# Causal mask for the row maxima: from VectorE's fused add-and-maximum to a TensorE product into PSUM

### What does this kernel compute?

```python
# first attention: B, T, D = 2, 1024, 128; 16 heads
scores = jnp.einsum('bhqd,bhkd->bhqk', q, k) / jnp.sqrt(jnp.float32(dh))
causal = jnp.triu(jnp.ones((T, T), dtype=bool), k=1)
scores = jnp.where(causal[None, None], jnp.float32(-1000000000.0), scores)
attn = jax.nn.softmax(scores, axis=-1)
out = jnp.einsum('bhqk,bhkd->bhqd', attn, v)
...
# second attention: no mask
attn = jnp.einsum("bhnd,bhmd->bhnm", q, k) * (1.0 / np.sqrt(DK))
attn = jax.nn.softmax(attn, axis=-1)
y = jnp.einsum("bhnm,bhmd->bhnd", attn, v)
```

### What does the change do?

On the diagonal TensorE runs a second product into the last 128 columns of each half's bank, a bf16 identity by a bf16 mask, which adds 0 or -1e30 to the scores. VectorE then takes a plain maximum of every unit. The tile `masked_scores` is gone, the f32 mask shrinks from 512 to 128 columns, and GpSimd makes a bf16 copy of it.

```diff
-    m["mask"] = sb("mask", [P, CH])
+    m["mask"] = sb("mask", [P, P])
...
-    masked_scores = sb("masked_scores", [P, MASKED_BUFS, CH])
+    maskb = sb("maskb", [P, P], BF16)
...
         nc.gpsimd.tensor_copy(identb[:], ident[:]).then_inc(identb_set, 1)
+
+        pool.wait_ge(m["mask_set"], 1)
+        nc.gpsimd.tensor_copy(maskb[:], m["mask"][:]).then_inc(identb_set, 1)
...
-                nc.tensor.matmul(bank(key)[:, 0:w],
+                mm = nc.tensor.matmul(bank(key)[:, 0:w],
                                  qm[rows, n % SLOTS, qb // QPC, pair, qb % QPC * P:qb % QPC * P + P],
                                  km[rows, n % SLOTS, pair, ck * CH:ck * CH + w],
-                                 start=True, stop=True).then_inc(made(key)[0], 1)
+                                 start=True, stop=not diag)
+                if not diag:
+                    mm.then_inc(made(key)[0], 1)
+            for half in range(2):
+                key = ("unit", u, half)
+                if diag:
+                    mm = nc.tensor.matmul(bank(key)[:, w - P:w], identb[:], maskb[:], start=False, stop=True)
+                    mm.then_inc(made(key)[0], 1)
...
-        pe.wait_ge(identb_set, 1)
+        pe.wait_ge(identb_set, 2)
...
-                scores = bank(key)[:, 0:w]
 
                 dve.wait_ge(*made(key))
-                if diag:
-                    nc.vector.tensor_tensor_reduce(masked_scores[:, masked_at(key), 0:w],
-                                                   m["mask"][:, CH - w:CH], scores, 1.0, -3e38, ALU.add, ALU.max, to
-                                                   ).then_inc(taken(key)[0], 1)
-                else:
-                    nc.vector.tensor_reduce(to, scores, X, ALU.max).then_inc(taken(key)[0], 1)
+                nc.vector.tensor_reduce(to, bank(key)[:, 0:w], X, ALU.max).then_inc(taken(key)[0], 1)
...
-        dve.wait_ge(m["mask_set"], 1)
```

More of the change, by code:

```diff
@@ L35 @@
 RING = 3
-MASKED_BUFS = RING + 4
 PROBS = 8
@@ L254, in _ @@
                                 pattern=[[-1, P]], channel_multiplier=1).then_inc(squares_set, 1)
-        last = m["mask"][:, CH - P:CH]
+        last = m["mask"][:]
         nc.gpsimd.affine_select(out=last, in_=last, compare_op=ALU.is_ge, fill=MASKED, base=0,
@@ L568, in bank @@
         return st[key[1] % 2][:, key[2], :] if opening(key) else ring[bank_of(key)]
-    def masked_at(key):
-        return RING + 2 * (key[1] % 2) + key[2] if opening(key) else bank_of(key)
     def made(key):
```

### What did one profiled run look like?

How to read it: one execution, slowest core, us unless ns; L and a number is a source line. 1 busy time by engine, 2 the same in 40 slices (tenths; PEclk the granted TensorE clock), 3 DMA queues, 4 the chain that set the end, 5 groups by cost and what they waited for, 6 DMA issues and landing times. The chain is left out here.

```text
span 822.9 us, 15442 instructions
## 1 busy us (share of the span) xinstructions
PE 685.8 (83%) x5342; PEld 258.4 (31%) x5343; DVE 616.6 (75%) x1516; ACT 491.7 (60%) x660; POOL 248.7 (30%) x529
## 2 busy tenths in 40 slices
PE   6635988888878888888999999999999999640994
PEld 3301332232323322222332222222222221440984
DVE  4868887877846788988789999999999960430564
ACT  1501676666638765666887777777777789300441
POOL 4631233223475422227410000000000000255586
PEclk9955999999969998999999999999999999855998
DMA  5432601211201220210030201011010000523120
GB/s 127 111 84 87 198 23 38 60 21 41 57 4 47 91 59 1 56 54 10 2 114 24 54 6 45 16 28 34 18 43 1 2 2 1 159 72 117 54 85 23
DMA packets 35832, 42.59 MB, mean 52 GB/s; under 512 B 8807, under 2 KB 25752, under 8 KB 35760
## 3 DMA queue, kind: packets, MB, share of 16 engines
q1 hardware_dynamic: 32848, 36.82, 16.4%
q0 software_dynamic: 2304, 3.75, 1.4%
q10 hardware_dynamic: 608, 1.07, 0.6%
HBM read 28.74 MB, written 12.93 MB: 51 GB/s over the span
## 5 line engine op out<-in xcount | busy, mean ns | idle before, releaser
L984 ACT ACTIVATE probs<-st 128x1024 f32<-128x1024 f32 x448 | 393.1, 930 | 135.6 <-PE st L842 133.1
L1098 DVE TENSOR_REDUCE maxima<-mx 128x1 f32<-128x512 f32 x624 | 394.5, 683 | 27.3 <-PE mx L825 24.3
L859 PE MATMUL po<-probs,vt 128*9 128x512 f32 (+3 forms) x1792 | 218.3, 560 | 4.6 <-POOL probs L717 4.3
L825 PE MATMUL mx<-km,qm 64*128 64x512 bf16 (+3 forms) x840 | 158.4, 368 | 46.7 <-DVE maxima L1098 28.9
L842 PE MATMUL st<-qm,km 64*128 64x512 bf16 (+3 forms) x896 | 161.5, 360 | 1.5 <-DVE maxima L1094 0.9
L842 PE MATMUL st<-qe,ke 64*128 64x512 bf16 (+3 forms) x896 | 161.4, 360 | 0.0
L825 PEld LDWEIGHTS mx<-km,qm 64*128 64x128 bf16 x840 | 47.8, 93 | 250.8 <-issue 133.4
L1094 DVE CUSTOM_DVE_ANT_0 masked_scores<-mask,mx 128x256 f32<-128x256 f32 (+3 forms) x216 | 96.4, 488 | 33.5 <-PE mx L825 32.7
L698 POOL TENSOR_TENSOR msplit<-negmax,zeros 128x16 bf16<-128x16 f32 x32 | 7.1, 221 | 277.2 <-DVE negmax L1103 277.2
L717 POOL TENSOR_SCALAR_AFFINE_SELECT probs<-probs 128x256 f32<-128x256 f32 x128 | 50.8, 409 | 101.1 <-ACT probs L984 100.6
L842 PEld LDWEIGHTS st<-qm,km 64*128 64x128 bf16 x896 | 45.9, 95 | 40.7 <-ACT probs L984 18.5
(11 more groups left out here) (186 smaller groups left out, 630.1 us busy)
## 6 DMA issues: line engine op xcount, KB each, us to landing
qm<-parts_q SPq DMA_DIRECT2D x60, 96.0 KB
km<-parts_k SPq DMA_DIRECT2D x60, 96.0 KB
w<-in_L_ffn_w SPq DMA_DIRECT2D x8, 512.0 KB, 7.8
qe<-mparts SPq DMA_DIRECT2D x192, 2.0 KB
slots<-no_token SPq DMA_DIRECT2D x1, 2955.5 KB, 14.6
moe_taken<-slots SPq DMA_DIRECT2D x23, 128.5 KB, 2.1
qm<-parts_q SPq DMA_DIRECT2D x30, 64.0 KB
km<-parts_k SPq DMA_DIRECT2D x30, 64.0 KB
```

The costliest lines, as they stand in the source:

```text
L825: nc.tensor.matmul(bank(key)[:, 0:w], qm[rows, n % SLOTS, qb // QPC, pair, qb % QPC * P:qb % QPC * P + P], km[rows, n % SLOTS, pair, ck * ...
L859: mm = nc.tensor.matmul(po[VW * j:VW * j + VD, q0:CH], vt[:, b, kb, H // 2 * half + PAIRS * g + pair, :], probs[:, (2 * s + pair) % PROBS, ...
L984: nc.scalar.activation(probs[:, (2 * s + pair) % PROBS, :, 0:w], st[pair][:, :, 0:w], ACT.Exp).then_inc(exp_done, 1)
L1098: nc.vector.tensor_reduce(to, scores, X, ALU.max).then_inc(taken(key)[0], 1)
```

### How fast was the old version?

| what | value |
|---|---|
| median of 3 runs | 822.25 us (819.97 to 823.46) |
| profiled execution | 824.7 us, its span 822.9 us |
| busy over the span | PE 685.8 us, DVE 616.6 us, ACT 491.7 us, POOL 248.7 us |
| 140 to 260 us (causal steps) | PE 100.64, DVE 86.97, ACT 72.15 of 120 us; granted clock 0.91 |
| 500 to 620 us (second layer) | PE 116.61, DVE 113.03, ACT 90.60 of 120 us; granted clock 1.00 |
| 80 to 305 us, masked maxima waiting for TensorE | 31.0 us in 51 waits |
| 80 to 305 us, TensorE's products of units waiting for VectorE | 11.5 us after plain, 7.5 us after masked maxima |
| masked maxima (L1094) | 216 from `mx`, mean 488 ns; 40 from `st`; 256 accumulator readouts, median 83 ns |
| plain maxima of 512 (L1098) | 624, mean 683 ns |

### Did it help?

Change in run time: +1.7%.

The changed kernel takes 835.85 us (median of 4 runs, 833.81 to 838.09) against 821.89 us before (4 runs, 819.97 to 823.46): ratio 1.0171, 95% interval 1.0133 to 1.0210. That is 14 us lost. The traced execution before had a mean granted clock of TensorE of 0.921, less than any of the 19 timed ones of that kernel in the first three experiments (0.923 to 0.935); the traced one after had 0.934. So part of the difference in clock between the two traces belongs to that execution and not to the change.

What follows compares the result with a forecast made beforehand. TensorE's order plus the handover of three banks was taken to bound the causal stage. Of 25 to 50 us added TensorE time, 16 us counted as delay, with nothing gained on VectorE or in the second layer: 838 us, range 824 to 854.

Steps and rivals of the forecast that it cites:

- VectorE gains nothing: Maxima on VectorE: gains almost nothing, since the 256 readouts of 83 ns (21 us) overlap the next operation.
- The rival that the banks come free sooner: Plain maxima free banks sooner, half of 21 us comes off, products fit TensorE's idle sixth: about 812 us; faster 0.11.
- A diagonal unit costs TensorE 0.23 to 0.46 us: Causal stage, each diagonal unit: 0.11 us shape change, two products of 0.06 to 0.12, up to 0.11 for the way back.
- 25 to 50 us paid, of which 16 us is delay: The 108 diagonal units after the opening: 25 to 50 us of TensorE's time, a bit under half the middle as delay.
- Where the slack is: Causal stage, no engine full: the slack takes some of the 25 to 50 us; no place was named.
- The opening hides its 20 diagonal units: Opening: its 20 diagonal units are limited by VectorE with two units of banks, which hides the added products.
- The second layer gives nothing back: Second layer: nearly full on both engines, so it gives back nothing of the delay.
- A better granted clock: TensorE's clock better than 0.91, part of the way to a faster kernel of about 812 us; faster by over 0.5%: 0.11.

Runs made afterwards that it cites:

- the first three experiments: Against the changed kernel: plain maxima without mask products, 822.72 us; mask products with fused maxima kept, 835.08 us; mask products cut to their neighbours' 64-row shape, 826.43 us.

### Why was the prediction right, and where its terms were off?

The forecast was 838 us, slower; 835.85 us was measured. The main cause of the measured outcome is TensorE's added work in the causal layer, where the mask products make each masked unit (a diagonal unit) 0.22 to 0.33 us longer, half or more of it for changes of tile shape. With the mask products alone, and VectorE's fused operation kept, the kernel took 835.08 us, as with the whole change; with plain maxima alone and no products it took 822.72 us against 821.48 us for the kernel before, which is no difference (ratio 1.0016, interval 0.9991 to 1.0041).

- **VectorE gains nothing.** Held. The 256 readouts of 83 ns look like 21 us, but the starts of the operations are as far apart with them as without: 0.61 us and 0.62 us at 512 columns, 0.35 us and 0.34 us at 256. The rival that the banks come free sooner fell with the run of plain maxima alone.
- **A diagonal unit costs TensorE 0.23 to 0.46 us.** It measured 0.22 us before a product of values, just under the range, and 0.33 us before scores, in its lower half. One change of shape is 0.11 us, as read beforehand; a full product of 128 bf16 columns is about 0.06 us, the lower end of the estimate of 0.06 to 0.12. The Trainium skill says in "TensorEngine Tiling (Array Packing)", Tiling Modes, Key Properties, that changing the tiling mode drains TensorE; the trace agrees, with 0.32 us in place of 0.21 us for the same pair of products when another shape follows. With the mask products cut to the 64-row shape of their neighbours the pair took 0.06 us and the kernel 826.43 us, a loss of 0.53% in place of 1.71%. With the full products run twice, and as many changes of shape, a stretch of 8.14 us with six diagonal units, which the change had made 1.24 us longer, became 1.90 us longer: half as much again, not double. So the changes of shape are a large part of the price.
- **25 to 50 us paid, of which 16 us is delay.** Its price was too high: with 7 of a group's 16 diagonal units followed by scores and 9 by values, the mean price at full clock is (7 x 0.33 + 9 x 0.22) / 16 = 0.27 us, so the 108 units after the opening pay 29 us and not 37.5, the middle. The loss was 14 us, of which some 1.5 us arose in the opening (below); the rest is 0.43 of the 29 us, the share that the forecast had used (16 of 37.5). No row stood behind that share, and it is a mean over chunks that differ, with the clock's return in it: that 838 came so near was in part luck.
- **Where the slack is** was not forecast. Over the end of a chunk of four steps, with six diagonal units, the kernel became 1.24 us longer of 1.65 us paid. In the three chunks of eight steps that have diagonal units and full clock in both kernels, it became 0.45, 1.77 and 1.83 us longer. Why these differ stays open.
- **The opening hides its 20 diagonal units.** Held in the main: from the first product of the units to the first exponential took 29.44 us before and 30.96 us after. It took 29.1 us with plain maxima alone, 31.3 us with the products alone and 33.2 us with the products twice, so the added 1.5 us is the products'. TensorE's granted clock is 0.50 there in the kernels before and after, the lower of its two levels, 1.2 GHz, and the price is higher: the two mask products and the change back took 0.33 us (47.23 to 47.56 us) in place of 0.22.
- **The second layer gives nothing back.** Held for its body: by the starts of ScalarE's copies of the outputs, the changed kernel is 9.8 us behind from 375 us to the end of the attention. Between 326 and 385 us, behind the last diagonal unit and with full clock in both kernels, 1.2 us did come back.
- **A better granted clock** was named on the side of a faster kernel, and it came, without turning the sign: from 140 to 320 us the three windows of 60 us went from 0.94, 0.89 and 0.94 to 1.00, 0.94 and 1.00. The delay fell from 12.6 to 11.0 us over a chunk of eight steps in which the clock was 0.86 before and 1.00 after. The Trainium skill says in "TensorE: Matmul & The Clock Gate", Part 1, that the throttled clock is the default and activity releases it; these rows agree, with TensorE busy for 161.7 of those 180 us in place of 153.5. The full products go with it: over whole executions the mean granted clock was 0.935 with the change and 0.934 with the products alone, but 0.930 before, 0.928 with plain maxima alone and 0.930 with the products in the 64-row shape. How much the clock gave back in all, no run separates. As an estimate: of 19 executions of the kernel before, the five with a clock of 0.933 to 0.935 took 820.0 us in the median against 821.5 us of all, so at the same clock the loss would be nearer to 16 us.

What stays open is how the delay splits between TensorE being busy and VectorE getting its banks later: each product that was added or cut moved both.

### What carries over to other kernels?

An operation and its accumulator readout cost what separates the starts of a row of them; summed records of a pipelined engine promise savings that are not there. Before a small product is moved onto TensorE, look at the tile shape of the products on either side: a mask product in another shape cost 0.22 to 0.33 us a unit, in the neighbours' shape 0.06 us. Work moved from an engine with idle time to another with idle time is not free when the two hand banks to each other: here a bit under half of what TensorE paid behind the opening became time.

### What did the runs show of the hardware that was not expected?

- Adding work to TensorE raised its granted clock. From 140 to 320 us it was 0.92 before, 0.94 with plain maxima alone and 0.95 with the mask products in the 64-row shape, but 0.98 with the change, 0.98 with the full products alone and 0.98 with them twice.
- Two full 128x128 bf16 products with the same weights, into two banks, took 0.12 us, while the two halves of the 64-row shape ran together in 0.06 us.
